# A one-launch four-layer graph network on eight cores: batches 2 and 3 of each core run four steps behind batches 0 and 1 between the second BatchNorm and the LSTM

### What is the reference?

```python
def reference(x, adj, ...):
    x = _layernorm(x + _L0_gnn_ref(x, adj, adj, ...))   # spectral conv, 4-head attention, MLP
    x = _layernorm(x + _L1_gnn_ref(x, adj, ...))        # graph conv, two BatchNorms over all 32 batches
    x = _layernorm(x + _L2_gnn_ref(x, adj, adj, ...))   # one-head masked attention
    x = _layernorm(x + _L3_gnn_ref(x, adj, ...))        # two graph convs, then windowed LSTMs
    return x

# _L2: Q, K, V = x@Wq+bq, x@Wk+bk, x@Wv+bv; attn = softmax(masked Q K^T * scale + alpha * pc)
#      refined = attn @ V @ Wo + bo + x
#      return refined + gamma * (pc @ refined - refined) * is_parent
# _L3: h = relu(adj @ (x @ Wg0 + bg0)); h = relu(adj @ (h @ Wg1 + bg1))
#      for p in 1, 2, 3, 4: an LSTM over each window of p nodes; its last state
#      replaces the last node of the window before the next p starts
```

### What was edited?

One constant and the times that `by_clock` gives change. Batches 0 and 1 keep their steps at k; batches 2 and 3 have them at k + 4. Stream 0 starts at 16 and stream 1 at 20, where they stood at 16 and 17.5; the unit pitch of 3 and the half-unit distance of 1.4 stay. No instruction is added, dropped or changed, only the order in each engine's queue; every wait on a semaphore stays.

```diff
-LAG, UNIT, SECOND, STAGGER = 0, 3, 1.4, 1.5
+LAG, UNIT, SECOND, STAGGER = 4, 3, 1.4, 1.5
...
-    at = [(k + LAG * b, 0, b, steps[name], (b,)) for b in range(OWN) for k, name in enumerate(CHAIN) if name in steps]
+    at = [(k + LAG * (b // SB), 0, b, steps[name], (b,)) for b in range(OWN) for k, name in enumerate(CHAIN)
+          if name in steps]
     for s in range(STREAMS):
-        start = len(CHAIN) + LAG * (SB * (s + 1) - 1) + STAGGER * s
+        start = len(CHAIN) + LAG * s + STAGGER * (s if LAG == 0 else 0)
         at += [(start + UNIT * u + SECOND * half, 1, s, f, (u, s)) for u in range(units) for half, f in halves]
```

### Where does the old version spend its time?

One profiled execution on the slowest core, in us unless ns is written; L12 is line 12 of the kernel. 1 busy time (PEld: TensorE's weight loads), 2 busy tenths in 40 slices (PEclk: granted clock), 3 DMA queues, 4 the chain that ended last, 5 costly groups with the idle time before them and its releaser, 6 DMA issues.

```text
span 629.8 us, 14023 instructions; the slowest of 8 cores (625.6 to 629.8 us)
## 1 busy us (share of the span) xinstructions
PE 566.6 (90%) x4438; PEld 450.9 (72%) x4438; DVE 414.9 (66%) x1694; ACT 435.4 (69%) x1195; POOL 230.6 (37%) x451
## 2 busy tenths in 40 slices
PE   4999799889999999999999999999864985989993
PEld 3899788767877777877878778777653433876883
DVE  5521534788889889889888888877853345743435
ACT  1443376979989889989989989989732933537552
POOL 1321433274464465355355446335442004020001
PEclk9999899999999999999999999999987896989987
DMA  8930000011011011011011011000000000000001
GB/s 252 322 101 0 2 2 2 3 35 35 2 36 35 2 35 34 3 35 36 2 35 35 2 35 36 2 2 2 2 1 1 0 1 1 1 0 1 1 2 33
DMA packets 14008, 18.28 MB, mean 29 GB/s; under 512 B 880, under 2 KB 10864, under 8 KB 13296
## 3 DMA queue, kind: packets, MB, share of 16 engines
q1 hardware_dynamic: 13936, 17.40, 9.1%
HBM read 16.87 MB, written 0.52 MB: 28 GB/s over the span
## 4 chain that ended last, share of the span: by engine, by line
PE 59%; DVE 8%; ACT 3%; issue 3%; POOL 2%; POOLq 0%; DVEq 0%; ACTq 0%
PE bank L907 7%; PE bank L1078 6%; PE bank L862 6%; PE bank L997 5%; PE bank L898 4%; PE bank L981 4%; PE bank L957 4%; PE bank L968 4%; PE bank L927 3%; PE bank L854 3%; PE bank L849 2%; PE bank L939 2%; PE bank L922 2%; PE bank L884 2%; PE bank L885 2%
## 5 line engine op out<-in xcount | busy, mean ns | idle before, releaser
L638 ACT ACTIVATE Ex<-bank,nmax 128x256 f32<-128x256 f32 x256 | 119.0, 478 | 43.2 <-DVE nmax L1279 43.2
L1279 DVE CUSTOM_DVE_ANT_0 bank<-bank,MaskBias 128x256 f32<-128x256 f32 x256 | 100.8, 450 | 21.2 <-PE bank L898 21.1
L494 POOL TENSOR_TENSOR ve<-mv,eps 128x2 f32<-128x2 f32 x104 | 22.6, 217 | 164.8 <-DVE mv L1233 163.6
L495 POOL TENSOR_TENSOR rs<-ve,nhalf 128x2 f32<-128x2 f32 x104 | 72.8, 700 | 8.1
L907 PE MATMUL bank<-ident,Ex 128*128 128x128 f32 x512 | 72.6, 275 | 1.6 <-ACT Ex L638 1.3
L651 ACT ACTIVATE PTs<-bank 128x512 f32<-128x512 f32 x128 | 66.6, 628 | 0.7 <-POOL Hall L482 0.7
L907 PEld LDWEIGHTS bank<-ident,Ex 128*128 128x128 f32 x512 | 58.5, 141 | 6.6 <-ACT Ex L638 5.2
L638 ACT ACTIVATION_READ_ACCUMULATOR Ex<-bank,nmax 128x1 f32 x256 | 53.6, 209 | 0.0
L1230 DVE BATCH_NORM_STATS2 bn<-bank 128x6 f32<-128x128 f32 x128 | 31.6, 288 | 18.8 <-PE bank L939 9.3
L482 POOL TENSOR_TENSOR Hall<-rows,Yt 128x512 f32<-128x512 f32 x16 | 20.8, 1302 | 58.6 <-ACT Yt L588 58.6
L862 PE MATMUL bank<-AhT,Xn 128*128 128x256 f32 x128 | 37.9, 420 | 4.2 <-POOL Xn L543 4.1
(11 more groups left out here) (239 smaller groups left out, 1395.1 us busy)
## 6 DMA issues: line engine op xcount, KB each, us to landing
Tring<-in_xT SPq DMA_DIRECT2D x16, 256.0 KB, 3.0
Xring<-in_x SPq DMA_DIRECT2D x16, 256.0 KB, 3.4
Hall<-in_xT SPq DMA_DIRECT2D x1, 2048.0 KB, 19.1
weights<-in_weights SPq DMA_DIRECT2D x1, 1152.0 KB, 10.6
Hall<-in_xT SPq DMA_DIRECT2D x1, 1024.0 KB, 12.9
Wih<-in_L_gnn_WihT SPq DMA_DIRECT2D x1, 1024.0 KB, 20.8
Whh<-in_L_gnn_WhhT SPq DMA_DIRECT2D x1, 1024.0 KB, 23.0
Hall<-in_xT SPq DMA_DIRECT2D x1, 768.0 KB, 8.2
```

What stands on the lines that cost most here:

```text
L495: return g.tensor_tensor(out_, tmp, nhalf[:, 0:n_], ALU.pow)
L638: e = a.activation(Ex[h][:, j, :], Hd[h][:, j * N:(j + 1) * N], ACT.Exp, scale=-1.0, bias=nmax[:, h, j:j + 1], accum_out=rsum[par][:, h, j ...
L1279: e = d.tensor_tensor_reduce(o, o, MaskBias[:, j, :], -1.0, LARGEST, ALU.add, ALU.min, nmax[:, h, j:j + 1])
```

### What were the times without the change?

| | before |
|---|---|
| median of 3 runs | 631.85 us (630.83 to 671.85) |
| the profiled execution's own time | 631.68 us |
| its span, slowest core | 629.8 us |
| spans of the 8 cores | 625.6 to 629.8 us |
| PE busy over the span | 566.6 us, 90% |
| ACT, DVE, POOL busy | 435.4, 414.9, 230.6 us |
| second BatchNorm's scale and shift ready | 520.8 us |
| first LSTM product | 565.6 us |
| last LSTM product | 618.6 us |

### Faster or slower?

New time over old: 1.0071, so slower.

| | before | after |
|---|---|---|
| median | 631.50 us | 635.87 us |
| ratio of times, 95% interval | | 1.0071 [1.0051, 1.0091] |
| profiled execution, span of its slowest core | 631.68, 629.8 us | 636.34, 634.4 us |
| BatchNorm's shift to the first LSTM product, median of 8 cores | 44.8 us | 44.0 us |
| first to last LSTM product | 53.2 us | 59.6 us |

The account below looks back on a forecast made before the run. TensorE was taken as mostly busy, starved only in the two LayerNorms where VectorE is full, with in-order queues and a fixed offset filling this badly. +2.4 + 2 + 0.5 - 0.9 = +4 gave 636 us, range 626 to 645.

Parts of the forecast that it names:

- The chain, predicted to end 50 us after the BatchNorm instead of 45: Attention chain: in queue order with durations of before, a1 of batches 2 and 3 ends 50 us after the BatchNorm, not 45.
- products blocked behind one another in the queue: TensorE's queue in the chain: batches 2 and 3 begin some 8 us late, then each pair waits behind the other.
- the net cost of the chain: Chain ending at 50 instead of 45 us, with stream 0's first unit of 2.6 us already done inside: net +2.4 us.
- The hidden state behind the other stream's first half: LSTM, stream 0: at a change of p nothing hides its later hidden state; 1.0 us of idle becomes about 2, twice.
- the crossing costs nothing where an input product of 1.8 us lies in between: LSTM away from changes of p: the input product of 1.8 us just hides the later hidden state of stream 0.
- that last unit: End of the LSTM: the last unit of stream 1 runs alone, costing 0.5 us.
- the gap at the start: One gap at the start goes, saving 0.9 us.
- The other side: LayerNorms: the pairs interleave, 7 us idle and lost clock return, half-clock stretch goes: 624 us; faster by over 2% given 3%.

### Why was the prediction right in its time, and where its steps missed?

It gave 636 us, and 635.87 were measured. The direction and the reason in outline are right: the fixed four steps don't fill TensorE's gaps, and the crossed order of the LSTM's halves adds waits. The size is right too, but that it came so close is in part luck. Three terms of the sum were wrong in size and partly cancelled, and the sum had no term for the clock, which made most of the lag's cost.

**The main cause.** Two things make the kernel slower: short waits put in front of TensorE, and products at half clock behind them. With the lag in the chain alone the kernel took 634.77 us (1.0049 of the kernel before); with the crossed order of the LSTM's halves alone 635.91 us (1.0064); with the whole change but uncrossed halves 633.18 us (1.0021). So the crossing is 3.1 of the change's 4.4 us by these ratios. The lag costs 3.6 us in the trace before the LSTM, of which the first LSTM unit that is moved into the chain and the smoother LSTM behind it give back about 1 us. Of the 3.6 us, 2.4 are half clock: they went when the short waits were filled with products that nobody reads.

**The chain, predicted to end 50 us after the BatchNorm instead of 45.** It ended 52.7 us after it on core 0, and 49.7 on the one core that kept its clock. The estimate laid out the queues with durations of before; in the changed kernel the attention product of the first pair (pv) and the first qk products of the second came behind 2.6 us of waits within 5 us and ran at half clock: 3.62 instead of 1.95 us for pv alone. With only these waits filled, by 11 products of the identity with itself, all eight cores reached the LSTM in 45.5 to 46.2 us, where with the lag alone seven had taken 48.4 to 48.6. The prediction put the lag's cost down to products blocked behind one another in the queue, and that part was small: taking away the longest such block (the second pair's transposes of y ahead of the first pair's pv) brought 0.6 us. On core 0 the lag alone added 1.0 us of idle time and 2.8 us of slower products. So the step that was mis-sized is the net cost of the chain, put at 2.4 us: it measured 5.1, and 2.1 on the core that kept its clock, so the missing part is the clock.

The Trainium skill, in "TensorE: Matmul & The Clock Gate", section "A second HAM failure mode: psum-queue depth-cycling", describes TensorE idling briefly between groups of matmuls often enough that its clock swings between the two levels. The trace agrees: the longest of the waits ahead of the fall was 1.13 us. The Trainium skill says in the same page's section "What's actually happening" that the activity monitor runs freely and doesn't start with the kernel, which fits that one core of eight, with nearly the same waits, kept 1.00 where the others fell to 0.50. The runs show that difference, not its origin; that core's clock was already higher in the chain's first 9 us.

**The hidden state behind the other stream's first half, predicted at 2 us for the changes of p.** Removing the crossing from the change saved 3.2 us in the trace. The wait lengths were not underestimated: in the change they were 1.40 and 1.56 us, less than the 2 us assumed for each, and there were two, where the kernel before had three of 0.92, 1.01 and 0.77 us. Without the crossing one of 1.01 us was left. So about 2.0 of the 3.2 us are waiting, and the rest are mostly slower products: behind the wait of 1.56 us TensorE's clock was 0.81 over 597 to 606 us, a mean of stretches at 1.00 and at 0.50. In the kernel before, the crossing alone made the three waits into 5.4 us, and three half-clock stretches out of one. The step that failed is the pricing of a wait at its own length. That the crossing costs nothing where an input product of 1.8 us lies in between was right: within a given p TensorE waited in none of the runs, but for 0.37 us ahead of the last unit of stream 1, which runs alone where the streams are one unit apart.

**The streams one unit apart: 0.5 us for that last unit, 0.9 us returned by the gap at the start.** That is 0.4 us returned. With the streams one unit apart and the halves uncrossed, the LSTM behind the chain gave back 2.5 us: net of the unit of 2.7 us moved into it, the chain ended 4.9 us later than before (5.1 with the halves crossed), and the last product of the LSTM only 2.4 us later. TensorE's waits in the LSTM shrank from 2.7 to 1.4 us in all (one of 1.01 at a change of p, one of 0.37 ahead of the last unit), and the half-clock stretch of before, 0.72 over 6 us, was gone. So 4.9 us where 2.4 were predicted, 3.2 where 2.0 were, and 2.5 given back where 0.4 were: +5.6 in the trace against +4 in the sum. The kernel's time grew by 4.4 us and not by 5.6, as it goes by the slowest core of each run and not by the median core; in the two traces that core's chain began 0.9 us earlier in the changed kernel.

**The other side.** The rival forecast was that the interleaving saves up to the 7 us of idle time in the two LayerNorms. Idle time didn't fall: up to the end of the last chain product TensorE idled 11.4 us on core 0 where it had idled 8.6. A lag of two steps ended level with no lag (0.9989, interval across 1), and a lag of four with its waits filled took 98.4 us from the BatchNorm to the last LSTM product where the kernel before takes 98.0. What filling the waits of the kernel before would bring was not tried.

### What carries over to other kernels?

When work is reordered on an engine with a clock that falls behind idle time, price each new wait with what follows it: here 2.6 us of short waits were followed by half clock, and TensorE needed 2.8 us more for the same products. A stretch in which TensorE is "busy" for 8 of 8 us is not good news until its granted clock has been read beside it, and the same stretch compared on a core that kept its clock shows about what it costs. In queues that two streams share, put each stream's dependent second half directly behind its first half: that alone saved 3.2 us here. Set the streams so far apart that one has a unit of work in hand where the other must wait.

### What did the runs show of the hardware that was not expected?

Idle matmuls can make a kernel faster: 11 products whose result nobody reads, placed in and beside waits of 0.3 to 1.1 us, took 2.4 us out of a stretch of 48.4 us. The attention product behind them took 1.95 us at full clock instead of 3.62 at half.

The clock of one program differs from core to core. With only the LSTM's halves crossed, two of the four cores of a die had a granted clock of 0.81 from 562 to 622 us, the other two 0.91, and ended some 2.7 us after the others (last LSTM product 104.9 and 105.0 us after the BatchNorm, 101.7 to 102.3 elsewhere). The Trainium skill, "TensorE: Matmul & The Clock Gate", section "Seeing it yourself", has a peak-current limiter that takes a whole die to 13/16 of the clock once three of its cores run dense matmuls. The granted clock of 0.81 is that ratio; but the other two cores of the same die were not held there.

The input products of the LSTM, whose moving operand is read with a step of p elements of float32, took 1.80 us for four gates at p = 3 with 170 columns and 1.80 us at p = 4 with 128 columns, from the start of one group to the start of the next, where the products with a dense operand took 1.16 and 0.91 us. At p = 2 with 256 columns the step was all but free, 1.82 against 1.73 us. In all three cases the operand stretches over some 512 elements, and the time goes with that stretch and not with the columns taken. At a clock of 0.81 the busy time of a dense group at p = 4 rose (1.24 instead of 1.07 us), that of a stepped one did not (1.99 instead of 1.98). The Trainium skill, "SBUF — State Buffer", section "Door 1: The DMA port swizzle", tells of 16-byte lines of which each needs two hits for full bandwidth. By that a step of 2 float32 is free and one of 4 is not, and the trace agrees. The same note of the Trainium skill gives 4 fp32 as how far a stride is free; here a step of 4 took twice the time of the dense operand, and the measurement decides.
